# A gated node update on one core: the candidate's two products side by side one round later, three buffers for the spread sums, centring in the round that measures

**Profiler page.** One profiled execution on the slowest core, in us unless ns is written; L12 is line 12 of the kernel. 1 busy time (PEld: TensorE's weight loads), 2 busy tenths in 40 slices (PEclk: granted clock), 3 DMA queues, 4 the chain that ended last, 5 costly groups with the idle time before them and its releaser, 6 DMA issues. The chain is left out here.

```text
span 4416.9 us, 85622 instructions
## 1 busy us (share of the span) xinstructions
PE 3447.0 (78%) x18076; PEld 2395.4 (54%) x18076; DVE 3110.5 (70%) x11417; ACT 2028.6 (46%) x4453; POOL 2648.3 (60%) x3536
## 2 busy tenths in 40 slices
PE   4666476999899899777896999888888877965552
PEld 2332233888677799633684555554444445655542
DVE  8776676888554577667676888668888886676552
ACT  5776233888544333233334888755555552320000
POOL 0565575222376466677456777566666666747766
PEclk9898798999999999899997999999999998987776
DMA  0342112455599799611695666455555552224433
GB/s 16 98 89 63 46 51 65 156 162 164 183 327 323 258 316 317 226 51 51 234 336 171 207 212 211 172 179 183 184 183 183 183 179 56 53 65 59 55 51 28
DMA packets 453631, 679.02 MB, mean 154 GB/s; under 512 B 117182, under 2 KB 198376, under 8 KB 453430
## 3 DMA queue, kind: packets, MB, share of 16 engines
q1 hardware_dynamic: 324952, 484.08, 34.1%
q0 software_dynamic: 72128, 91.02, 9.9%
q10 hardware_dynamic: 56448, 102.79, 6.3%
HBM read 430.98 MB, written 246.63 MB: 153 GB/s over the span
## 5 line engine op out<-in xcount | busy, mean ns | idle before, releaser
L1136 POOL COPY nodes_cut<-sums_by_node 128x128 f32 x1568 | 478.0, 347 | 498.8 <-PE nodes_psK L1147 397.4
L1040 PE MATMUL edges_psS<-edges_own,edges_x 128*128 128x512 f32 (+3 forms) x1176 | 389.4, 480 | 199.5 <-issue 126.4
L1040 PEld LDWEIGHTS edges_psS<-edges_own,edges_x 128*128 128x128 f32 x1176 | 231.9, 207 | 415.4 <-issue 351.2
L1846 POOL DMA_INDIRECT edges_x<-x,edges_ends x392 | 375.1, 957 | 135.0 <-issue 111.3
L2463 POOL DMA_INDIRECT out<-attend_sum_sums,attend_sum_to x196 | 329.3, 1680 | 146.8 <-DMA out<-attend_sum_sums,attend_sum_to 68.7
L253 PE MATMUL attend_sum_psS<-attend_sum_msg,attend_sum_eq 128*128 128x128 f32 x1568 | 233.7, 323 | 206.5 <-DVE attend_sum_msg L2418 206.5
L253 PEld LDWEIGHTS attend_sum_psS<-attend_sum_msg,attend_sum_eq 128*128 128x128 f32 x1568 | 228.4, 237 | 211.8 <-DVE attend_sum_msg L2418 165.4
L707 POOL DMA_INDIRECT sorted_records<-spread_records,spread_to x196 | 192.4, 982 | 240.6 <-DVE spread_to L640 183.9
L1161 PE MATMUL nodes_psP<-nodes_sum_rows,nodes_place 128*128 128x128 f32 x2352 | 332.1, 284 | 0.0
L1156 ACT ACTIVATE nodes_sum_rows<-nodes_psK 128x512 f32<-128x512 f32 x392 | 232.9, 594 | 188.0 <-PE nodes_psK L1147 178.9
L1161 PEld LDWEIGHTS nodes_psP<-nodes_sum_rows,nodes_place 128*128 128x128 f32 x2352 | 286.6, 192 | 31.1 <-issue 21.1
(11 more groups left out here) (299 smaller groups left out, 9624.9 us busy)
## 6 DMA issues: line engine op xcount, KB each, us to landing
nodes_rank_row<-rank_rows SPq DMA_DIRECT2D x392, 128.0 KB
rows_turned<-edges_node_hT SPq DMA_DIRECT2D x98, 512.0 KB
nodes_hT<-rows_turned SPq DMA_DIRECT2D x196, 256.0 KB, 4.5
x<-nodes_new ACTq DMA_DIRECT2D x196, 256.0 KB, 4.7
above_rows<-nodes_above_mean SPq DMA_DIRECT2D x98, 260.0 KB, 4.3
h<-nodes_h ACTq DMA_DIRECT2D x98, 256.0 KB, 3.0
edges_node_x<-h SPq DMA_DIRECT2D x98, 256.0 KB, 4.5
near_rows<-edges_node_near SPq DMA_DIRECT2D x98, 256.0 KB
```

Of the source, the lines that this page charges most:

```text
L1040: i = pe.matmul(psS[:, s % 2, 0:w], x[:, s, j, :], own[:, s % 2, j, 0:w], start=j == T - 1, stop=j == 0)
L1136: i = nc.gpsimd.tensor_copy(self.cut[:, s % 2, j * P:(j + 1) * P], self.so.sums[:, bass.ds(at, P)])
L1846: pool.indirect_dma_start(x[:, s, j, :], None, table, at).then_inc(gathered[s], 16)
```

**Old kernel.**

| | before |
|---|---|
| time, median of 3 | 4420.47 us |
| time of the profiled execution | 4419.1 us |
| span of the profiled execution | 4416.9 us |
| TensorE / VectorE busy, 3200 to 3400 us | 164.71 / 163.98 us of 200 |
| ScalarE / GpSimd busy, 3200 to 3400 us | 103.50 / 135.61 us of 200 |
| granted TensorE clock, 3200 to 3400 us | 1.00 |
| first product of psC, first to last start | 2880.1 to 3629.0 us |

**Reference program.**

```python
hx = jnp.concatenate([node_feats, agg], axis=-1)
z = jax.nn.sigmoid(hx @ W_z + b_z)
r = jax.nn.sigmoid(hx @ W_r + b_r)
h_tilde = jnp.tanh(jnp.concatenate([r * node_feats, agg], axis=-1) @ W_h + b_h)
return (1.0 - z) * node_feats + z * h_tilde
...
x = x + ...                                        # residual
h = jnp.maximum(_layernorm(x, axis=-1), 0.0)       # what the next layer reads
```

**Change tried.** The first half of psC moves from `gates` (round i, group i-2) to `candidate` (group i-3), directly before the second half. On TensorE `turn_back` comes ahead of `place_sums` and `candidate` goes last. aT gets three buffers in place of two, and ScalarE's copy into it now waits for the complete candidate of three groups earlier. VectorE's `centre` has delay 6, that of `measure`, in place of 7. On ScalarE `above_mean` goes ahead of `squash_r` and `sums_out`.

```diff
-        hT, z, z_part = ph.sb("hT", [P, R, GW]), ph.sb("z", [P, H, GW]), ph.sb("z_part", [P, H, GW])
-        aT, r, t = (ph.sb(n, [P, 2, GW]) for n in ("aT", "r", "t"))
+        aT, hT, z, z_part = ph.sb("aT", [P, H, GW]), ph.sb("hT", [P, R, GW]), ph.sb("z", [P, H, GW]), ph.sb("z_part", [P, H, GW])
+        r, t = (ph.sb(n, [P, 2, GW]) for n in ("r", "t"))
...
             over_groups(dve, NG, (add, 6), (weigh, 8), (count, 6), (mark, 0), (dot, 8), (measure, 6), (reset_h, 2), (add_z, 2),
-                        (centre, 7), ring=R)
+                        (centre, 6), ring=R)
...
-                pe.matmul(psZ[:, :], W["z"][:, 1, :], aT[:, s % 2, :], start=True, stop=True).then_inc(z_in, 1)
+                pe.matmul(psZ[:, :], W["z"][:, 1, :], aT[:, s % H, :], start=True, stop=True).then_inc(z_in, 1)
+
+            def candidate(g, s, k, back):
                 if back >= 2:
                     pe.wait_ge(cand_ready, g - 1)
-                pe.matmul(psC[:, s % 2, :], W["h"][:, 1, :], aT[:, s % 2, :], start=True, stop=False).then_inc(gated, 1)
-
-            def candidate(g, s, k, back):
+                pe.matmul(psC[:, s % 2, :], W["h"][:, 1, :], aT[:, s % H, :], start=True, stop=False)
                 pe.wait_ge(reset, g + 1)
                 pe.matmul(psC[:, s % 2, :], W["h"][:, 0, :], r[:, s % 2, :], start=False, stop=True).then_inc(cand, 1)
...
-            over_groups(pe, NG, (spread.turn(pe), 1), (gates, 2), (candidate, 3), (place_sums, 1), (turn_back, 5), ring=R)
+            over_groups(pe, NG, (spread.turn(pe), 1), (gates, 2), (turn_back, 5), (place_sums, 1), (candidate, 3), ring=R)
...
-                if back >= 2:
-                    act.wait_ge(gated, g - 1)
-                nc.scalar.activation(aT[:, s % 2, :], psA[:, :], ACT.Copy).then_inc(aT_ready, 1)
+                if back >= H:
+                    act.wait_ge(cand, g - H + 1)
+                nc.scalar.activation(aT[:, s % H, :], psA[:, :], ACT.Copy).then_inc(aT_ready, 1)
...
-            over_groups(act, NG, (squash_z, 3), (bend, 4), (store, 6), (spread.keep_rows(nc, act), 1), (squash_r, 2), (sums_out, 1),
-                        (above_mean, 7), ring=R)
+            over_groups(act, NG, (squash_z, 3), (bend, 4), (store, 6), (spread.keep_rows(nc, act), 1), (above_mean, 7),
+                        (squash_r, 2), (sums_out, 1), ring=R)
```

More of the change, by code:

```diff
@@ L2011, in gated_nodes @@
         z_in, r_in, z_ready, r_ready = (ph.sem(n) for n in ("z_in", "r_in", "z_ready", "r_ready"))
-        reset, gated, cand, cand_ready = (ph.sem(n) for n in ("reset", "gated", "candidate", "candidate_ready"))
+        reset, cand, cand_ready = (ph.sem(n) for n in ("reset", "candidate", "candidate_ready"))
         mixing, back_turned, added = ph.sem("mixing"), ph.sem("back_turned"), ph.sem("added")
@@ L2165, in gates @@
                 pe.matmul(psR[:, :], W["r"][:, 0, :], hT[:, s, :], start=True, stop=False)
-                pe.matmul(psR[:, :], W["r"][:, 1, :], aT[:, s % 2, :], start=False, stop=True).then_inc(r_in, 1)
+                pe.matmul(psR[:, :], W["r"][:, 1, :], aT[:, s % H, :], start=False, stop=True).then_inc(r_in, 1)
                 if back:
                     pe.wait_ge(z_summed, g)
-                pe.matmul(psZ[:, :], W["z"][:, 1, :], aT[:, s % 2, :], start=True, stop=True).then_inc(z_in, 1)
+                pe.matmul(psZ[:, :], W["z"][:, 1, :], aT[:, s % H, :], start=True, stop=True).then_inc(z_in, 1)
+            def candidate(g, s, k, back):
                 if back >= 2:
                     pe.wait_ge(cand_ready, g - 1)
-                pe.matmul(psC[:, s % 2, :], W["h"][:, 1, :], aT[:, s % 2, :], start=True, stop=False).then_inc(gated, 1)
-            def candidate(g, s, k, back):
+                pe.matmul(psC[:, s % 2, :], W["h"][:, 1, :], aT[:, s % H, :], start=True, stop=False)
                 pe.wait_ge(reset, g + 1)
```

**After the run.** Faster: a run takes 1.6% less time than it did.

The changed kernel took 4348.76 us (median of 4 runs, 4345.78 to 4353.92) beside 4421.83 us for the kernel before: a ratio of 0.9837, interval 0.982 to 0.9854, 73 us less. The span of its profiled execution is 4343.9 us, against 4416.9 us.

What follows compares the result with a forecast made beforehand. The ring through centring and tanh made 7.84 us a round; opened, the store's ring leaves about 7.25. Over some 95 rounds 0.59 us each is 56 us: 4365 us predicted, between 4315 and 4410.

Steps and rivals of the forecast that it cites:

- A ring closes the old round: Changed stage: z addition, centring, above_mean, sigmoid, tanh, three GpSimd operations and r times h close a loop; round 7.84 us.
- The change opens the ring: Centring is finished a round before above_mean wants it; psC's first product no longer waits for tanh in the same round.
- A second ring, through the store of above: After the z addition, SyncE's z_part, residual and store of above free the buffer for measuring; 7.1 to 7.4 us.
- 7.25 us a round and 56 us gained: Round of about 7.25 us in place of 7.84; 0.59 us each over some 95 full rounds is 56 us.
- 4.65 to the measuring: From the issue of the store of above to the measuring, whose buffer that store frees: 4.65 us.
- 0.54 to 0.8 for r times h: VectorE's product r times h after the change: 0.54 to 0.8 us, depending on what GpSimd does then.
- TensorE alone would need 6.4 us a round: TensorE's round in this stage less its wait for tanh: 7.84 - 1.4 = 6.4 us.
- The other side: GpSimd still on r times h; store's ring at 7.84 us; candidate, tanh 0.2 us a round more; 4440 us; slower: 0.05.

**Why the prediction was right, and where its steps were off.**

The main cause of the 73 us is the centring, moved one round earlier, together with ScalarE's above_mean ahead of its other work; the two were always moved together. With these alone put back to their old places in the changed kernel, the time was 4422.5 us, 0.9988 of the kernel before (interval 0.9978 to 0.9997); with these alone moved in the kernel before it was 4356.2 us, 0.9837, the ratio of the whole change.

- *A ring closes the old round: z addition, centring, above_mean, sigmoid, tanh, three GpSimd operations, r times h held behind the third, z addition.* Right. In the kernel before, 71 of the 74 products r times h between 2900 and 3480 us ended 0.54 to 0.62 us behind GpSimd's third operation; in the changed one 78 of 82 meet no end of a mix operation and take 0.66 us at the median. With that GpSimd operation cut from 1.27 to 0.73 us the old round fell from 7.84 to 7.30 us; the same cut in the changed kernel left its round at 7.1 us.
- *The change opens the ring, since centring is ready a round early and psC's first product no longer waits for tanh.* The first half carries it all, or nearly all. The moved product, TensorE's new order and the third aT buffer, without the centring, bring some 5 us (ratio 0.9988, interval 0.9978 to 0.9997); with the old place of the product and the new centring, TensorE's weight load still waited 1.0 us a round for tanh, and the ratio was that of the whole change.
- *A second ring, through the store of above, stays at 7.1 to 7.4 us, so 7.25 us a round and 56 us gained.* (The tile holds a group's rows less their mean, in three buffers; the measuring of a group waits until SyncE's store of the group three earlier has landed.) Right in kind, and the step that was mis-sized. The median round is 7.09 us and the stage lost 70.5 us. Its terms (1.08 us to the store's issue, 4.65 to the measuring, 0.29 to r times h, 0.54 to 0.8 for r times h, 0.68 for the z addition) add up to 7.24 to 7.50 us and not to 7.1 to 7.4, so 7.25 was about the lowest that they gave. Two of them were too long. The 4.65 us came from a single round; in the changed kernel the store lands 4.19 us after its issue and the measuring starts 0.23 us later, 4.42 us in all (medians over 80 groups; 4.56 before the change). And r times h, no longer held, lets the next z addition start 0.58 us after its own start, near the lower end of what was allowed for it. With 1.77 us from the z addition's start to the store's issue and 0.30 from the measuring to r times h that gives 7.07 us. That this ring is the bound was shown by six buffers for above in the changed kernel: the measuring's wait of 1.96 us a round vanished and the time fell to 4262.2 us.
- *TensorE alone would need 6.4 us a round.* Wrong: with six buffers it did a round in 6.06 us, without idle time. I had taken the wait shown for one matmul off the round and called the rest work. The matmul's wait was 1.4 us a round where its weight load waited 2.2 us for the same tanh (kernel before, 2900 to 3600 us: total us, times, longest us):

```profile
PEld nodes_psC L2172 <- ACT nodes_t L2211: 193.7, 88, 2.4
```

So some of what was called work can have been waiting too; no run tests that. The forecast did not hang on it, since the store's ring is longer.

- *The other side: GpSimd still falls on r times h and the round stays.* A mix operation held r times h in 4 of 82 products only.

What I had not seen is how the two rings hung together: I had taken the store's ring for one that only stays behind the first. Six buffers for above in the unchanged kernel, with the centring still in the ring, gave 4348.8 us, as much as the change. The late landing of the store pushed r times h behind GpSimd's third operation; without that it got in behind the second, and the ring measured 6.97 us. Either ring opened gives some 70 to 80 us, both together some 164 us (4425.9 to 4262.2).

What bounds the kernel with both rings open was not tried. TensorE and VectorE show no idle time there, VectorE's r times h is again held behind a GpSimd operation (0.878 us in place of 0.66), and no run tells which of the two engines is the last.

**What to carry to other kernels.**

When no engine is full, follow the waits from an operation back to the same operation one round earlier, and add up: if the sum is the round, that ring is likely the bound, and an edit helps where it takes a member out, shortens one, or changes what a member stands behind. TensorE's 1.4 us wait for tanh looked like the thing to remove, and moving the product that waited was worth some 5 us; a centring of 0.15 us at the wrong delay, moved with the step that reads it, was worth 70 us. A buffer ring whose store comes back just in time is a second such ring: compare the store's landing with the start of the operation that overwrites the tile (0.23 us apart in the changed kernel).

**What the runs showed of the hardware.**

A VectorE product of two SBUF operands (128x512, float32) took 0.66 us where no operation of GpSimd's mix held it and 1.30 us at the median in the old stage, where it ended 0.54 to 0.62 us after the end of the GpSimd operation under way. It goes the other way as well: where VectorE's product came first, GpSimd's addition took 1.60 us in place of 1.27 (medians of the kernels with six buffers, and of the kernel before). The centring, with one SBUF operand, was held too: in the kernels with six buffers it took about 0.63 us in place of 0.15 and ended 0.02 to 0.03 us behind GpSimd's third operation in all 174 rounds between 2900 and 3480 us. So in these rounds the two engines took turns, and an operation's duration in the profile holds the time that it stood behind the other engine.

The Trainium skill, page "SBUF — State Buffer", section "Who interferes with whom", says that a VectorE instruction with two SBUF inputs contends with a GpSimd instruction that reads SBUF, that the ports they share are an exclusive lock, and that the order of issue decides which of the two waits. By that rule the product ends at a fixed time after GpSimd's end, and the trace agrees: 0.54 to 0.62 us behind GpSimd's third operation in 71 of 74 rounds before the change, and 0.55 us behind its second in the other three.
